# A deep fused network on eight cores: the turning of x ahead of most warming matmuls, and a new order of all steps

**Trace summary.** One profiled execution on the slowest core, in us unless ns is written; L12 is line 12 of the kernel. 1 busy time (PEld: TensorE's weight loads), 2 busy tenths in 40 slices (PEclk: granted clock), 3 DMA queues, 4 the chain that ended last, 5 costly groups with the idle time before them and its releaser, 6 DMA issues.

```text
span 308.3 us, 4397 instructions; the slowest of 8 cores (303.5 to 308.3 us)
## 1 busy us (share of the span) xinstructions
PE 286.3 (93%) x1524; PEld 237.3 (77%) x1524; DVE 243.7 (79%) x379; ACT 197.8 (64%) x377; POOL 55.6 (18%) x48
## 2 busy tenths in 40 slices
PE   5899999999999869999999999999999889698995
PEld 5789988888888657877787767799998656486883
DVE  2465789888888897999989888748478688788993
ACT  1657689989684547778786884442599844623750
POOL 0000032111158210054255400000021120100000
PEclk9998899988999989999999999899999999979999
DMA  7999999999779275778868778408955898203000
GB/s 189 326 327 329 331 343 342 343 340 360 250 249 299 82 253 174 290 251 314 243 215 294 262 214 260 175 2 225 267 141 158 234 258 250 92 0 104 0 1 34
DMA packets 10966, 68.02 MB, mean 221 GB/s; under 512 B 1344, under 2 KB 1600, under 8 KB 3904
## 3 DMA queue, kind: packets, MB, share of 16 engines
q1 hardware_dynamic: 10944, 67.74, 68.2%
HBM read 67.47 MB, written 0.26 MB: 220 GB/s over the span
## 4 chain that ended last, share of the span: by engine, by line
PE 81%; DVE 8%; ACT 5%; issue 3%; POOL 1%; DMA 1%; ACTq 0%; POOLq 0%; DVEq 0%
PE bank_o L626 23%; PE bank_q L626 23%; PE bank_q L608 5%; PE bank_s L770 4%; PE bank_vs L798 4%; PE bank_vs L626 3%; PE bank_t L748 3%; PE bank_p L779 2%; PE bank_s L626 2%; DVE split L1225 2%; PE bank_vs L770 2%; PE bank_q L645 1%; ACT split L1033 1%; PE bank_vs L793 1%; PE bank_vs L645 1%
## 5 line engine op out<-in xcount | busy, mean ns | idle before, releaser
L1225 DVE TENSOR_TENSOR split<-raw,split 128x1024 fp32r<-128x1024 f32 (+4 forms) x94 | 146.6, 1585 | 15.8 <-ACT split L1033 15.6
L1033 ACT ACTIVATE split<-raw 128x1024 fp32r<-128x1024 f32 (+5 forms) x94 | 120.1, 1306 | 10.5 <-PE bank_o L626 7.0
L626 PE MATMUL bank_o<-split,OT 128*128 128x512 f32 (+1 forms) x240 | 60.8, 405 | 0.0
L626 PE MATMUL bank_q<-split,hid 128*128 128x512 f32 (+1 forms) x240 | 58.9, 395 | 0.0
L626 PEld LDWEIGHTS bank_o<-split,OT 128*128 128x128 f32 (+1 forms) x240 | 44.7, 191 | 9.9 <-issue 0.3
L626 PEld LDWEIGHTS bank_q<-split,hid 128*128 128x128 f32 x240 | 44.6, 192 | 8.3
L1600 POOL TENSOR_TENSOR prob<-prob,sinv 128x512 f32<-128x512 f32 (+1 forms) x20 | 21.4, 1068 | 116.3 <-DVE sinv L1350 113.6
L1101 ACT ACTIVATE prob<-bank_s,bias 128x64 f32<-128x64 f32 (+1 forms) x56 | 18.2, 344 | 4.4 <-DVE bias L1341 4.4
L1357 DVE TENSOR_TENSOR OT<-bank_vs,OT 128x512 fp32r<-128x512 f32 (+1 forms) x20 | 13.7, 686 | 9.1 <-ACT OT L1033 8.9
L1583 POOL TENSOR_TENSOR qn<-rotary 128x512 f32<-128x512 f32 x9 | 16.1, 1784 | 26.4 <-DVE rotary L1304 22.8
L608 PE MATMUL bank_q<-split,hid 128*128 128x512 f32 (+2 forms) x72 | 16.5, 375 | 1.8 <-ACT hid L1033 1.7
(11 more groups left out here) (253 smaller groups left out, 413.2 us busy)
## 6 DMA issues: line engine op xcount, KB each, us to landing
raw<-in_weights SPq DMA_DIRECT2D x54, 1024.0 KB, 7.8
raw<-in_weights SPq DMA_DIRECT2D x7, 768.0 KB, 5.3
inv<-in_ffn SPq DMA_DIRECT2D x1, 1152.0 KB, 17.6
four<-in_fourier SPq DMA_DIRECT2D x1, 832.0 KB, 8.1
rope_sb<-in_rope SPq DMA_DIRECT2D x1, 512.0 KB, 17.7
raw<-in_weights SPq DMA_DIRECT2D x1, 512.0 KB, 3.7
raw<-in_weights SPq DMA_DIRECT2D x1, 384.0 KB, 8.2
route_sb<-in_route SPq DMA_DIRECT2D x1, 324.0 KB, 8.2
```

What stands on the lines that cost most here:

```text
L626: mm = pe.matmul(out, lhs[i][a], rhs[i][b], start=first and i == a == b == 0, stop=last and i == len(lhs) - 1 and (a, b) == passes[2][:2])
L1033: act.activation(dst, src, ACT.Copy, **scaled).then_inc(act_done, one(step, event))
L1225: dve.tensor_tensor(w[:, 1, half(i, h)], raw[i % RAW_SLOTS][:, half(i, h)], f(w[:, 0, half(i, h)]), ALU.subtract).then_inc(dve_done, one(s ...
```

**Timings so far.**

| | before |
|---|---|
| time, median of 3 runs | 310.0 us (309.94 to 310.57) |
| profiled execution, its own time | 310.36 us |
| its span, slowest core | 308.3 us (cores 303.5 to 308.3) |
| PE busy | 286.3 us, 93% |
| DVE busy | 243.7 us, 79% |
| ACT busy | 197.8 us, 64% |
| POOL busy | 55.6 us, 18% |
| DMA | 68.02 MB, mean 221 GB/s |
| chain of waits | PE 81%, DVE 8%, ACT 5%, issue 3% |

**Task.**

```python
x = x + tanh(g_xattn[0]) * L0_xattn(layernorm(x), ctx, Wq, Wk, Wv, Wo)      # 32 heads of 128, 4 key heads; keys of ctx and x
x = x + tanh(g_ffn[0])   * L0_ffn(layernorm(x), w_gate, w_up, w_down, ...)  # quantized, silu
x = x + tanh(g_xattn[1]) * L1_xattn(layernorm(x), ctx, ctx, pos, mask, ...) # rotary, 8 key heads
x = x + tanh(g_ffn[1])   * L1_ffn(layernorm(x), W_org, lora_down, lora_up, lora_keys, Wq)
x = x + tanh(g_xattn[2]) * L2_xattn(layernorm(x), ctx, Wq, Wk, Wv, Wo)      # 16 heads of 96
x = x + tanh(g_ffn[2])   * L2_ffn(layernorm(x), W_base, b_base, W_router, A, B)
x = x + tanh(g_xattn[3]) * L3_xattn(layernorm(x), ctx, ctx)                 # autocorrelation by Fourier matrices
x = x + tanh(g_ffn[3])   * L3_ffn(layernorm(x), w_gate_up, w_down)          # 512 -> 2 x 1376 -> 512
```

**Change tried.** Only the list of steps is new. At the start 5 warming matmuls stand ahead of the norm and the turning of x instead of 12, and 12 behind the turning of the context instead of 14. The other groups of warming matmuls go from 14, 3, 15 and 3 to 12, 4, 10 and 5 matmuls. In all stages the split words and many other steps stand in other places: the values of layer 1 are made ahead of OUT:0, the gates later and the mask earlier in layer 0, two context products of layer 3 earlier or later. The sets of products, copies and splits are the same, apart from the warming matmuls.

```diff
-LAYER0 = """QUERIES:0:0 hi HI QUERIES:0:1 lo lo lo QTURN:0:0 LO lo HI KEYS:0:0 QTURN:0:1 hi hi hi KEYS:0:1 QUERIES:0:2 HI hi lo lo lo hi lo
-    SCORES:0:0 SCORES:0:1 QTURN:0:2 GATES QUERIES:0:3 SCALE:0:0 QUERIES:0:4 lo lo QTURN:0:3 lo SCALE:0:1 PTURN:0:0 HI SCORES:0:2
-    QTURN:0:4 HOT SCALE:0:2 QUERIES:0:5 lo PV:0:0 HI LO PTURN:0:1 hi SCORES:0:3 hi hi lo QTURN:0:5 lo QUERIES:0:6 HI LO PV:0:1
-    PTURN:0:2 HI SCALE:0:3 SCORES:0:4 LO lo hi HI hi LO WO:0:0 QUERIES:0:7 lo SCALE:0:4 PV:0:2 QTURN:0:6 KEYS:1:0 lo HI HI lo
-    PTURN:0:3 SCORES:0:5 HI lo LO WO:0:1 PV:0:3 PTURN:0:4 HI SCALE:0:5 HI SCORES:0:6 hi QTURN:0:7 LO SCALE:0:6 MASK WO:0:2 PV:0:4
-    PTURN:0:5 lo LO lo hi lo lo hi WO:0:3 PV:0:5 HI SCORES:0:7 lo PTURN:0:6 LO LO hi lo LO lo LO HI LO hi HI SCALE:0:7 LO LO lo
-    WO:0:4 LO HI LO LO WO:0:5 hi PV:0:6 PTURN:0:7 hi LO ROPE GAIN0 PV:0:7 WO:0:6 hi KROPE:0 lo lo WO:0:7 OUT:0 HI"""
-FEED0 = """LN:f0 KTURN:0 QUANT0 KEYS:1:1 LO HI LO VALUES:1:0 lo HI KROPE:1 QTURN0:0 QTURN0:1 GATE0 hi QUANT0I HI VALUES:1:1 QTURN0:2 LO hi
-    KTURN:1 lo DOWN0 WARM:p:14:104 LO"""
...
-FEED1 = """LN:f1 TURN:f1 lo HI HI hi LORA1 HI lo LOGIT1 SCORE1 COEF1 lo BASE1 HTURN1 BASE1LO HI UP1 WARM:v:15:106 hi hi hi ADD1"""
...
+START = """WARM:q1:5:103 LN:a0 LO LO LO TURN:a0 TURN:ctx SPREAD:ctx hi lo HI WARM:q1:12:9 LO LO HI lo VALUES:0:0 lo lo HI VALUES:0:1 lo"""
+LAYER0 = """QUERIES:0:0 lo hi lo HI lo QUERIES:0:1 QTURN:0:0 HI KEYS:0:0 lo HI QTURN:0:1 KEYS:0:1 HI QUERIES:0:2 lo hi LO lo SCORES:0:0 HOT
+    SCORES:0:1 QTURN:0:2 HI QUERIES:0:3 SCALE:0:0 QUERIES:0:4 LO HI PTURN:0:0 SCALE:0:1 SCORES:0:2 lo QTURN:0:3 lo lo hi lo
+    QUERIES:0:5 PV:0:0 PTURN:0:1 hi HI MASK QTURN:0:4 hi lo SCALE:0:2 QUERIES:0:6 SCORES:0:3 LO QTURN:0:5 PV:0:1 PTURN:0:2 hi WO:0:0
+    lo hi hi lo SCALE:0:3 SCORES:0:4 lo LO hi PV:0:2 WO:0:1 PTURN:0:3 SCALE:0:4 HI LO lo LO QTURN:0:6 lo hi lo QUERIES:0:7 lo HI
+    PV:0:3 PTURN:0:4 hi HI SCORES:0:5 HI LO LO SCALE:0:5 hi lo HI LO WO:0:2 QTURN:0:7 HI SCORES:0:6 lo lo SCALE:0:6 hi hi KEYS:1:0
+    PV:0:4 PTURN:0:5 HI SCORES:0:7 lo lo WO:0:3 PV:0:5 PTURN:0:6 SCALE:0:7 WO:0:4 WO:0:5 HI lo HI hi lo GATES LO PV:0:6 PTURN:0:7
+    ROPE HI LO hi GAIN0 HI lo PV:0:7 WO:0:6 WO:0:7 LO lo hi hi KROPE:0 hi lo HI VALUES:1:0 HI OUT:0"""
+FEED0 = """LN:f0 QUANT0 KEYS:1:1 KTURN:0 LO KROPE:1 lo QTURN0:0 QTURN0:1 GATE0 LO hi HI KTURN:1 QUANT0I VALUES:1:1 QTURN0:2 LO lo DOWN0 lo
+    hi WARM:p:12:104"""
...
+FEED1 = """LN:f1 TURN:f1 lo LO HI hi lo LORA1 LO hi HI LOGIT1 HI SCORE1 COEF1 LO hi BASE1 HTURN1 BASE1LO HI hi hi UP1 WARM:v:10:106 HI ADD1"""
...
```

More of the change, by code:

```diff
@@ L300, in tiles_of @@
     return []
-START = """LO LO WARM:q1:12:103 LO LN:a0 TURN:a0 LO TURN:ctx SPREAD:ctx hi HI WARM:q1:14:9 hi VALUES:0:0 HI HI VALUES:0:1"""
-LAYER0 = """QUERIES:0:0 hi HI QUERIES:0:1 lo lo lo QTURN:0:0 LO lo HI KEYS:0:0 QTURN:0:1 hi hi hi KEYS:0:1 QUERIES:0:2 HI hi lo lo lo hi lo
-    SCORES:0:0 SCORES:0:1 QTURN:0:2 GATES QUERIES:0:3 SCALE:0:0 QUERIES:0:4 lo lo QTURN:0:3 lo SCALE:0:1 PTURN:0:0 HI SCORES:0:2
-    QTURN:0:4 HOT SCALE:0:2 QUERIES:0:5 lo PV:0:0 HI LO PTURN:0:1 hi SCORES:0:3 hi hi lo QTURN:0:5 lo QUERIES:0:6 HI LO PV:0:1
-    PTURN:0:2 HI SCALE:0:3 SCORES:0:4 LO lo hi HI hi LO WO:0:0 QUERIES:0:7 lo SCALE:0:4 PV:0:2 QTURN:0:6 KEYS:1:0 lo HI HI lo
-    PTURN:0:3 SCORES:0:5 HI lo LO WO:0:1 PV:0:3 PTURN:0:4 HI SCALE:0:5 HI SCORES:0:6 hi QTURN:0:7 LO SCALE:0:6 MASK WO:0:2 PV:0:4
-    PTURN:0:5 lo LO lo hi lo lo hi WO:0:3 PV:0:5 HI SCORES:0:7 lo PTURN:0:6 LO LO hi lo LO lo LO HI LO hi HI SCALE:0:7 LO LO lo
-    WO:0:4 LO HI LO LO WO:0:5 hi PV:0:6 PTURN:0:7 hi LO ROPE GAIN0 PV:0:7 WO:0:6 hi KROPE:0 lo lo WO:0:7 OUT:0 HI"""
@@ new lines @@
+FEED0 = """LN:f0 QUANT0 KEYS:1:1 KTURN:0 LO KROPE:1 lo QTURN0:0 QTURN0:1 GATE0 LO hi HI KTURN:1 QUANT0I VALUES:1:1 QTURN0:2 LO lo DOWN0 lo
+    hi WARM:p:12:104"""
+LAYER1 = """LN:a1 TURN:a1 hi LO hi HI QUERIES:1:0 hi QUERIES:1:1 QROPE:0 LO LO LO HI HI QROPE:1 LO QTURN:1:0 hi hi QUERIES:1:2 hi hi
+    SCORES:1:0 lo hi QUERIES:1:3 SCALE:1:0 QROPE:2 QTURN:1:1 lo HI SCORES:1:1 HI hi LO hi HI SCALE:1:1 QROPE:3 hi hi PTURN:1:0
+    QUERIES:1:4 QTURN:1:2 PV:1:0 SCORES:1:2 LO SCALE:1:2 PTURN:1:1 WO:1:0 QROPE:4 QTURN:1:3 PV:1:1 hi SCORES:1:3 LO hi QROPE:5
+    QUERIES:1:5 hi hi lo PTURN:1:2 hi SCALE:1:3 QTURN:1:4 hi QROPE:6 QUERIES:1:6 lo PV:1:2 QTURN:1:5 hi SCORES:1:4 QUERIES:1:7 HI LO
+    HI lo QTURN:1:6 SCALE:1:4 PTURN:1:3 HI SCORES:1:5 QROPE:7 lo SCALE:1:5 WO:1:1 PV:1:3 PTURN:1:4 SCORES:1:6 hi WO:1:2 LO LO
+    QTURN:1:7 lo PV:1:4 PTURN:1:5 hi SCALE:1:6 HI SCORES:1:7 HI HI lo SCALE:1:7 hi WO:1:3 PV:1:5 LO PTURN:1:6 hi hi WO:1:4 HI PV:1:6
+    LO LO HI lo PTURN:1:7 WO:1:5 HI PV:1:7 LO lo GAIN2 HI lo HI LO WO:1:6 WO:1:7 lo lo OUT:1 FOLD1 hi WARM:v:4:107"""
@@ new lines @@
+FEED1 = """LN:f1 TURN:f1 lo LO HI hi lo LORA1 LO hi HI LOGIT1 HI SCORE1 COEF1 LO hi BASE1 HTURN1 BASE1LO HI hi hi UP1 WARM:v:10:106 HI ADD1"""
+LAYER2 = """LN:a2 TURN:a2 QUERIES:2:0 HI VALUES:2:0 LO HI hi LO KEYS:2:0 HI LO KEYS:2:1 lo VALUES:2:1 LO lo lo QTURN:2:0 lo hi lo lo HI LO
+    lo QUERIES:2:1 lo hi SCORES:2:0 LO QTURN:2:1 lo QUERIES:2:2 SCALE:2:0 hi SCORES:2:1 lo SCALE:2:1 QTURN:2:2 PTURN:2:0 hi
+    QUERIES:2:3 PV:2:0 PTURN:2:1 hi SCORES:2:2 lo SCALE:2:2 QTURN:2:3 PV:2:1 HI lo WO:2:0 hi SCORES:2:3 PTURN:2:2 LO SCALE:2:3
+    WO:2:1 HI PV:2:2 PTURN:2:3 LO PV:2:3 hi lo WO:2:2 HI hi LO HI lo HI hi LO LO WO:2:3 CONTEXT3:0 lo hi OUT:2"""
@@ new lines @@
+FEED2 = """LN:f2 TURN:f2 HI lo CONTEXT3:1 ROUTE2 LO BIAS2 HI BASE2 BASE2LO HTURN2 hi ADD2 CONTEXT3:2"""
+MIX = """LN:a3 CONTEXT3:3 FORWARD3:0 FORWARD3:1 HI INVERSE3:0 INVERSE3:1 HI HI TOP3:0 SUMS3:0 CONTEXT3:4 HI hi REST3:0 NORM3:0 PICK3:0
+    WTURN3:0 TOP3:1 SUMS3:1 NORM3:1 REST3:1 PICK3:1 MIX3:0 lo WTURN3:1 RESULT3:0 MIX3:1 HI LO RESULT3:1 SUM3 WARM:v:5:109"""
+FEED3 = """LN:f3 TURN:f3 LO GATE3:0 HI hi HI hi HI LO hi GATE3:1 lo LO HI HTURN3:0 GATE3:2 LO hi hi HI GATE3:3 HTURN3:1 HTURN3:2 hi LO
+    GATE3:4 HI LO LO HI HTURN3:3 GATE3:5 LO LO LO DOWN3:0 HTURN3:4 LO DOWN3:1 HTURN3:5 hi lo DOWN3:2 hi hi lo LO ADD3"""
```

**Outcome.** The edit saved 0.64% of the run time.

The new kernel takes 308.3 us (median of 11 runs, 307.4 to 309.1) where the kernel before takes 310.0 us (median of 11 runs). The medians are 1.7 us apart; the ratio of the two kernels is 0.9936, with a 95% interval of 0.9916 to 0.9955, which is 2.0 us less. Executions in which one die ran at a lower granted clock and took over 1% longer are left out of all medians and ratios here. The profiled execution took 308.87 us; its slowest core has a span of 307.1 us.

A forecast was written before the change was run, and what follows sets the result against it. PE was taken to bound the kernel, busy 286.3 of 308.3 us. Savings of 1.6 at the start and 0.4 before layer 1 took 310.0 to 308.0 us, shaded to 308.2; range 305.6 to 311.0.

The forecast's parts named there:

- new stalls: Anywhere in the kernel: small new stalls, for which the forecast was shaded from 308.0 to 308.2 us.
- the largest term of the sum: Kernel start: fewer warming passes ahead of the turning of x let the first useful matmul come earlier, 1.6 us saved.
- a part that the sum put at nothing: New places of splits, of layer 1's values and of the gates: taken as 0, with a scatter of 1.5 us.
- The start: Ahead of layer 0: turning of x starts 2.0 us sooner; 1.6 taken, 0.7 if the second warming group runs at 189 ns.
- The new places of steps: Splits, values of layer 1 and gates in new places: no gain or loss, 0 with a scatter of 1.5 us.
- the way to the other side: Layers without PE slack: splits or evictions queue behind others, four stalls of 1.2 us, giving 312.8 us; slower given 0.21.
- Four fewer passes ahead of layer 1: Before layer 1: zn is ready at 121.81 while 28 passes run until 122.61; 24 passes save 0.4 us.
- The rest of the new order, from layer 1 on: Layer 1 onward: new places of steps taken as 0; fewer passes before layer 2 save nothing.

**Why the time came out as predicted, and the reasons only in part.**

The main cause: the shorter warming ahead of the turning of x takes about 1.6 us from a core on average (303.55 to 301.98 us), and the new order behind the gate products of layer 0's feed-forward part lets the slowest of the eight cores keep that gain, since it takes away or cheapens a stretch in which PE's granted clock is halved. Neither moved the time alone. With only the warming counts changed the kernel took 0.9994 of the time before, with everything but the start 1.0006, with the whole change 0.9934 (each beside the kernel before on its own chip). The counts plus one edit of that feed-forward part, which turns the second half of layer 1's keys ahead of its values and so cuts PE's pause there from 2.26 to 1.43 us, gave 0.9900. That edit also moves the keys' rotary and half a split; which of its moves is needed was not tested. Of two cores whose start ran alike, the one with the counts alone took 305.0 us, with three stretches of half clock, and the one with the edit besides 301.3 us, with none.

Point by point:

- **The total was right, in part by luck.** Forecast were 308.2 us, from 2.0 us saved less 0.2 for new stalls; measured 308.3 us and a ratio of 0.9936, which is 2.0 us. But the largest term of the sum did not reach the slowest core by itself, and a part that the sum put at nothing was needed for it.
- **The start: right for a core, wrong as a share of the time.** The prediction took 1.6 us, between 2.0 if the second warming group ran at 117 ns a pass and 0.7 if it ran at 189 ns. Both happened in one execution: core 1 ran it in 2.84 us, core 4 in 4.56 us. The 189 ns were no bound either, since that figure is itself a mean over two rates: all at the lower rate, 24 passes took 5.49 us, or 229 ns each, on three cores of the kernel before. From the arrival of x to the first product the median core went from 10.3 to 8.5 us. But the metric is the slowest core. From the slowest core of the one trace to that of the other the start became only 0.3 us shorter (9.67 to 9.40 us), and with the warming counts alone the slowest core did not move (304.7 us against 304.6 us).
- **The step that failed: one trace was taken for all cores.** The prediction summed terms along one core. Yet in the kernel before, three stages already had two lengths, on different cores: layer 0's feed-forward part 17.9 or 19.3 us, layer 1's 14.1 or 15.3 us, layer 3's mixing 16.0 or 16.9 us. The longer one comes where the granted clock falls to 0.50, PE's lower level of 1.2 GHz, for 3.4 us, after a pause of 2.2 us in the first of them and after shorter pauses in the others. The earlier start changed which cores meet it: with the warming counts alone, cores with two or three such stretches rose from 8% to 44%, and the slowest of eight is drawn from them. Which core meets how many follows its start: in that kernel a second warming group of 4.13 to 4.47 us went with none, of 4.95 to 5.03 us with three. The Trainium skill, TensorE: Matmul & The Clock Gate, section "What's actually happening", says that the watch over PE's activity runs freely and does not reset when a kernel starts, so that the point of change varies. By that rule the same passes may be slow on one core and fast on the next, as measured: 4.56 and 2.84 us for the same 24.
- **The new places of steps: taken as 0, in fact needed.** The turning of the second key half moved ahead of VALUES:1:1, and its rotary ahead of a split on DVE. In the kernel before PE stood still for 2.26 us there and six of eight cores then ran its 12 passes in 4.2 to 4.6 instead of 3.0 us. After the change two of eight got half clock in that stage, already on the gate products, and it cost them 0.9 us instead of 1.4. Between the slowest cores of the two traces this stage gave 0.7 us and layer 3's mixing, where no core had half clock any more, 0.9 us. Why it went there is not shown.
- **What the new order cost.** With the new order of layer 0 and its feed-forward part alone, the addition of layer 0's output started 1.20 us after PE's last product, behind a half-tile split on DVE, instead of 0.82 us; layer 0 took 83.5 instead of 83.1 us. This is the kind of loss that the prediction named as the way to the other side. It cost 0.4 us once, not 1.2 us four times.
- **Four fewer passes ahead of layer 1: half the size.** 0.4 us was forecast. From the end of layer 0's feed-forward part to the end of layer 1's attention, kernels with the same order of steps took 69.71 us with 28 passes and 69.52 us with 24: 0.2 us. In the whole new kernel, with its new order of layer 1, it was 69.65 us.
- **The rest of the new order, from layer 1 on,** gave 0.9995 alone, no change that can be measured, as forecast. It isn't shown whether it helps or harms beside the other parts, nor what the new places of the splits in the start are worth: with the warming counts and the new order of layer 0 and its feed-forward part alone the ratio was 0.9957, and the interval overlaps that of the whole change.

Left open is why a given start brings a core's half clock in one stage and not in another. The traces show that the two go together, not what decides it. The two groups of cores differ by 2 us in layer 0 (84.8 and 86.8 us in the new kernel), and the granted clock there is 0.81 for longer on one die (30 us on core 4, 11 us on core 0); on that die the stage is as long as before the change.

**What to carry to other kernels.**

Where a kernel runs on many cores and is timed by the slowest, compare the length of each stage over all cores before summing terms along one: a stage with two lengths is a lottery, and a gain ahead of it may be eaten by the core that loses. Look at short pauses of PE first. Here 18 warming passes less at the start moved the time only once a pause of 2.3 us had been cut to 1.4 by placing four transposes in it. And take parts of a combined change both alone and together, since two parts that show nothing alone may make the whole gain.

**What was not expected of the hardware.**

- A pause of PE of 2.2 to 2.3 us was followed on six of eight cores by 3.4 us at a granted clock of 0.50, with PE busy all through. Such stretches also came without a pause of that length: ahead of one of them PE was busy for 1.69 of 2.10 us. One stretch cost a core 0.9 to 1.4 us according to what fell into it: 1.4 in the values of layer 1, 1.2 in layer 1's feed-forward part, 0.9 in the mixing of layer 3.
- With that pause cut to 1.43 us and only the warming counts changed besides, no core of eight had half clock in the stage.
- At the start, 24 equal passes took 2.84 us on one core and 4.56 us on another, in the same execution, and the granted clock was listed as 1.00 for both.
